# An LSTM on one core: the state of steps 0 to 6 handed on in one part of 128 units instead of two of 64

## The edit

In steps 0 to 6 (`raw`, and `now < RAW - 1` on ScalarE) the cell state's add, its tanh, the scaled state and the transpose are each one operation over 128 columns in place of two over 64. Each raises its semaphore by 2 at its end, so the counts that others wait for are unchanged. Step 7 and all later ones keep the two parts. TensorE's program is not changed.

```diff
--- before.py
+++ after.py
@@ -358,10 +358,16 @@
                 act.activation(o_act[:, u, :].rearrange("p (a x) -> p x a", a=M),
                                bank[:, 2 * P:3 * P].rearrange("p (x a) -> p x a", a=M), ACT.Sigmoid,
                                scale=back).then_inc(o_ready, 1)
-                for f in range(PARTS):
-                    act.wait_ge(c_ready, PARTS * now + f + 1)
-                    act.activation(of_blocks(tc[:, u, :], f), of_units(c[:, u, :], f), ACT.Tanh)\
-                       .then_inc(tc_ready, 1)
+                if known(i) and now < RAW - 1:
+                    act.wait_ge(c_ready, PARTS * now + PARTS)
+                    act.activation(tc[:, u, :].rearrange("p (a x) -> p x a", a=M),
+                                   c[:, u, :].rearrange("p (x a) -> p x a", a=M), ACT.Tanh)\
+                       .then_inc(tc_ready, PARTS)
+                else:
+                    for f in range(PARTS):
+                        act.wait_ge(c_ready, PARTS * now + f + 1)
+                        act.activation(of_blocks(tc[:, u, :], f), of_units(c[:, u, :], f), ACT.Tanh)\
+                           .then_inc(tc_ready, 1)
                 seed(i, s + PB)
                 if known(i) and now == T - EARLY - 1:
                     move_if(T - 3)
@@ -571,23 +577,27 @@
                 nc.vector.tensor_tensor(out=ig[:, :], in0=if_act[:, u, 0, :], in1=g_act[:, u, :],
                                         op=ALU.mult).then_inc(ig_ready, 1)
                 dve.wait_ge(ig_ready, now + 1)
-                for f in range(PARTS):
-                    nc.vector.tensor_tensor(out=of_units(c[:, u, :], f), in0=of_units(fc[:, :], f),
-                                            in1=of_units(ig[:, :], f), op=ALU.add).then_inc(c_ready, 1)
+                if raw:
+                    nc.vector.tensor_tensor(out=c[:, u, :], in0=fc[:, :], in1=ig[:, :],
+                                            op=ALU.add).then_inc(c_ready, PARTS)
+                else:
+                    for f in range(PARTS):
+                        nc.vector.tensor_tensor(out=of_units(c[:, u, :], f), in0=of_units(fc[:, :], f),
+                                                in1=of_units(ig[:, :], f), op=ALU.add).then_inc(c_ready, 1)
                 if not last and r == CH - 1:
                     dve.wait_ge(step_scales_ready, chunk_of(i, k) + 2)
-                for f in range(PARTS):
+                if raw:
+                    dve.wait_ge(tc_ready, PARTS * now + PARTS)
+                    nc.vector.scalar_tensor_tensor(
+                        out=h_full[:, :], in0=tc[:, u, :], scalar=to_h, in1=o_act[:, u, :],
+                        op0=ALU.mult, op1=ALU.mult).then_inc(h_hi_ready, PARTS)
+                    dve.wait_ge(h_hi_ready, PARTS * now + PARTS)
+                    nc.vector.transpose(hT_full[:, 1 - u, :, :].rearrange("p m b -> p (m b)"),
+                                        h_full[:, :]).then_inc(hT_hi_ready, PARTS)
+                for f in range(0 if raw else PARTS):
                     mine = slice(CW * f, CW * f + CW)
                     dve.wait_ge(tc_ready, PARTS * now + f + 1)
-                    if raw:
-                        nc.vector.scalar_tensor_tensor(
-                            out=h_full[:, mine], in0=tc[:, u, mine], scalar=to_h,
-                            in1=o_act[:, u, mine], op0=ALU.mult, op1=ALU.mult).then_inc(h_hi_ready, 1)
-                        dve.wait_ge(h_hi_ready, PARTS * now + f + 1)
-                        nc.vector.transpose(
-                            hT_full[:, 1 - u, MW * f:MW * f + MW, :].rearrange("p m b -> p (m b)"),
-                            h_full[:, mine]).then_inc(hT_hi_ready, 1)
-                    elif not last:
+                    if not last:
                         nc.vector.scalar_tensor_tensor(
                             out=h_part[:, HI, mine], in0=tc[:, u, mine], scalar=to_h,
                             in1=o_act[:, u, mine], op0=ALU.mult, op1=ALU.mult).then_inc(h_hi_ready, 1)
```

## What the kernel has to compute

```python
def step(carry, xw_t):
    prev_h, prev_c = carry
    a = xw_t + prev_h @ Wh                 # Wh: 512 x 2048
    i = jax.nn.sigmoid(a[:, :Hdim])
    f = jax.nn.sigmoid(a[:, Hdim:2 * Hdim])
    o = jax.nn.sigmoid(a[:, 2 * Hdim:3 * Hdim])
    g = jnp.tanh(a[:, 3 * Hdim:])
    next_c = f * prev_c + i * g
    next_h = o * jnp.tanh(next_c)
    return ((next_h, next_c), next_h)

xW = jnp.einsum('ntd,dg->ntg', x, Wx) + b  # x: 32 x 128 x 512
c0 = jnp.zeros_like(h0)                    # h0: 32 x 512
_, hs = jax.lax.scan(step, (h0, c0), jnp.swapaxes(xW, 0, 1))
return x + jnp.swapaxes(hs, 0, 1)
```

## Baseline

| what | value |
| --- | --- |
| time, median of 3 (lowest to highest) | 699.38 us (699.29 to 699.59) |
| time of the profiled execution | 699.65 us |
| span in its profile | 697.9 us |
| TensorE matmul busy | 689.7 us (99%) |
| VectorE busy | 503.3 us (72%) |
| ScalarE busy | 326.5 us (47%) |
| granted TensorE clock over the span | 1.0 |
| chain that ended last | TensorE 93%, DMA 3%, VectorE 2%, ScalarE 1% |

### One profiled run, no edit

How to read it: one execution, slowest core, us unless ns; L and a number is a source line. 1 busy time by engine, 2 the same in 40 slices (tenths; PEclk the granted TensorE clock), 3 DMA queues, 4 the chain that set the end, 5 groups by cost and what they waited for, 6 DMA issues and landing times.

```text
span 697.9 us, 30537 instructions
## 1 busy us (share of the span) xinstructions
PE 689.7 (99%) x12391; PEld 327.3 (47%) x12391; DVE 503.3 (72%) x1865; ACT 326.5 (47%) x863; POOL 13.5 (2%) x40
## 2 busy tenths in 40 slices
PE   8999999999999999999999999999999999999997
PEld 2333444444444444444444444444444444444445
DVE  3889877777677777776777776777767777777665
ACT  4877444444443443544444444444444344354442
POOL 0000000000000000000000000000000000000000
PEclk9999999999999999999999999999999999999999
DMA  8711211011111011111011111101111101111100
GB/s 307 255 41 39 48 44 30 23 40 45 45 45 35 23 32 45 45 45 40 24 26 45 45 45 45 27 23 41 45 45 45 35 23 32 45 30 30 31 15 18
DMA packets 56870, 33.92 MB, mean 49 GB/s; under 512 B 6417, under 2 KB 55697, under 8 KB 55953
## 3 DMA queue, kind: packets, MB, share of 16 engines
q1 hardware_dynamic: 56464, 33.48, 17.6%
q10 hardware_dynamic: 386, 0.17, 0.1%
HBM read 25.24 MB, written 8.39 MB: 48 GB/s over the span
## 4 chain that ended last, share of the span: by engine, by line
PE 93%; DMA 3%; DVE 2%; SPq 1%; ACT 1%; issue 0%; DVEq 0%; ACTq 0%
PE gates L679 45%; PE gates L686 43%; DMA wh_raw<-in_L_cond_Wh_dram 3%; PE gates L700 3%; PE gates L723 1%; DVE wh_part L447 1%; PE gates L800 1%; SPq L215 0%; SPq L247 0%; ACT tc L363 0%; SPq L242 0%; ACT if_act L352 0%; SPq L249 0%; DVE ig L571 0%; DVE hT_full L587 0%
## 5 line engine op out<-in xcount | busy, mean ns | idle before, releaser
L679 PE MATMUL gates<-wx_part,x_part 128*32 128x512 f16 x5952 | 342.7, 379 | 0.0
L686 PE MATMUL gates<-wh_part,hT 128*32 128x512 f16 x5616 | 323.5, 379 | 0.3 <-DVE hT L606 0.3
L679 PEld LDWEIGHTS gates<-wx_part,x_part 128*32 128x32 f16 x5952 | 160.1, 97 | 163.9 <-issue 4.3
L686 PEld LDWEIGHTS gates<-wh_part,hT 128*32 128x32 f16 x5616 | 143.0, 97 | 160.7 <-DVE hT L595 33.2
L352 ACT ACTIVATE if_act<-gates,unscale 128x256 f32<-128x256 f32 x128 | 60.5, 473 | 326.6 <-PE gates L686 307.4
L569 DVE TENSOR_TENSOR fc<-if_act,c 128x128 f32<-128x128 f32 x128 | 37.3, 292 | 121.8 <-ACT if_act L352 121.8
L591 DVE SCALAR_TENSOR_TENSOR h_part<-tc,h_scale,o_act 128x64 f16<-128x64 f32 x240 | 63.7, 266 | 30.4 <-ACT tc L363 30.1
L332 ACT ACTIVATE gates<-bias_units,seed_scale 128x512 f32<-128x512 f32 x124 | 83.3, 672 | 0.0
L363 ACT ACTIVATE tc<-c 128x64 f32<-128x64 f32 x256 | 60.1, 309 | 30.7 <-DVE c L575 30.7
L595 DVE STREAM_TRANSPOSE hT<-h_part 128x64 f16<-128x64 f16 x240 | 58.9, 245 | 8.3
L358 ACT ACTIVATE o_act<-gates,unscale 128x128 f32<-128x128 f32 x128 | 62.9, 491 | 0.0
(11 more groups left out here) (70 smaller groups left out, 203.6 us busy)
## 6 DMA issues: line engine op xcount, KB each, us to landing
x_res<-in_x_dram SPq DMA_DIRECT2D x128, 64.0 KB, 2.0
x_raw<-in_x_dram SPq DMA_DIRECT2D x126, 64.0 KB, 2.0
out_dram<-out_buf SPq DMA_DIRECT2D x124, 64.0 KB, 1.6
wx_raw<-in_L_cond_Wx_dram SPq DMA_DIRECT2D x4, 1024.0 KB, 9.2
wh_raw<-in_L_cond_Wh_dram SPq DMA_DIRECT2D x3, 1024.0 KB, 14.4
wh_raw<-in_L_cond_Wh_dram SPq DMA_DIRECT2D x2, 512.0 KB, 17.6
out_dram<-out_buf SPq DMA_DIRECT2D x4, 48.0 KB, 2.3
x_raw<-in_x_dram ACTq DMA_DIRECT2D x2, 64.0 KB, 3.7
```

Source lines behind the costliest of these rows:

```text
L679: last = nc.tensor.matmul(gates[Q * j:Q * j + Q, s % PB, :], x_part[:, a, s % CH, m, :], unit_block(wx_part, b, m, j), start=False, stop=F ...
L686: last = nc.tensor.matmul(gates[Q * j:Q * j + Q, s % PB, :], hT[:, s % 2, a, m, :], unit_block(wh_part, b, m, j), start=False, stop=stop, ...
```

## A guess before measuring

The prediction took TensorE's wait for the transposed state as the bound in steps 0 to 6: 0.31 us a step, 2.2 us over seven, less about 0.2 and 0.1 us absorbed, about +1.8 us, 701.2 us (700.3 to 702.3).

## Timing with the edit

The kernel needs nearly the same time, 0.48% more.

The changed kernel took 702.88 us (702.59 to 703.13, 4 runs) against 699.41 us of the kernel before in the same call: a ratio of 1.0048, with a 95% interval of 1.0037 to 1.0060, so it is slower by about 3.5 us. Timed once more beside the experiments it stood at 1.0061 (1.0048 to 1.0075).

A forecast was written before the change was run, and what follows sets the result against it.

The forecast's parts named there:

- the four links grow only by the length of their operations: Steps 0 to 6, add to transpose: longer operations alone add 0.31 us a step, 2.2 us over seven steps.
- The claim that TensorE has no slack here: Steps 0 to 6: the chain is as long as the product of x, so delay moves TensorE nearly one for one.
- The 0.3 us that VectorE was to give back: VectorE finishes a step's state sooner; late weight conversion, as in step 1, absorbs about 0.2 us, steps 4 and 7 0.1 more.
- The way to the other side: Links grow some 0.05 us each, late steps absorb 0.3 us: about +1.1 us, 700.5 us; chance within 0.2% 0.30.

## Review

### Why the prediction was wrong in size

The forecast was slower by 1.8 us, because the first usable state comes later in seven steps and nothing gives that back. The kernel became slower by 3.5 us (702.88 against 699.41 us, ratio 1.0048, 1.0037 to 1.0060). The direction and the path were right; the sum lacked a term as large as the one that it had.

- **The main cause.** In a step the chain from ScalarE's first gate operation to TensorE's load of the state grew from 2.32 to 2.91 us, and this growth has two parts of nearly equal size. The four operations of 128 columns (the cell state's add, its tanh, the scaled state, the transpose) take 0.32 us longer than the first halves of 64 columns did. Each of them also raises its semaphore by 2, which puts 0.26 to 0.28 us more into the gaps of a step. With the wide operations kept and the increments made 1, the stretch from step 0's first gate operation to the load behind step 7 took 46.86 us in place of 48.69, and the kernel 701.07 us where the change took 703.84 us in the same call, and 702.88 us when it was first timed. With the halves kept and the increments made 2, the stretch took 46.97 us in place of 44.97, and the kernel 701.42 us against 699.33 us. So of the 3.72 us by which the change made the stretch longer, 1.83 us go with the increments and 1.89 us with the width.

- **The step that failed: the four links grow only by the length of their operations.** The links are the four operations, from the cell state's add to the transpose. The forecast put 0.31 us on them: add 0.07, tanh 0.11, scaled product 0.07, transpose 0.06. The trace after shows 0.07, 0.12, 0.07 and 0.06, so those terms were right to 0.01 us. What was not priced was the `PARTS` in `then_inc(..., PARTS)`. In the changed kernel's chain of waits an instruction of the sequencer, EVENT_SEMAPHORE, stands ahead of each of the four, with 17 ns (ScalarE) or 21 ns (VectorE) of its own and some 0.04 us of issue behind it, where the kernel before has 0.02 us of issue in all.

- **The count of instructions says the same.** The change takes out 28 operations and the profile has only one instruction less (30,536 against 30,537). With increments by 1 it has 30,509, exactly 28 less. The 27 that came in are the 28 wide operations less one: in step 3 the scaled state waits for two semaphores and so had a wait of its own before. With the halves and increments by 2 it has 30,585, 48 more: 56 halves, less the seven second adds, which wait for nothing, less that same one. So the extra instruction comes where an operation both waits and raises a semaphore by 2: its wait becomes an instruction of its own. It fits all three counts, and the trace of the changed kernel has seven EVENT_SEMAPHORE at each of the four waits; with increments by 1 only the one of step 3 is left. What inside the chip or the compiler makes it so is not shown.

- **What the skill says beside it.** The Trainium skill, "Trainium Kernel Development and Optimization", Key Constraints, has compute semaphores increment by 1; here increments by 2 work, and cost 0.06 to 0.08 us each where the operation also waits. The Trainium skill, "Perfetto Trace Analysis", Identifying Dependency Chains, says that EventSemaphore instructions may be inserted ahead of an instruction that waits on several engines. The trace agrees for the scaled state of step 3, which waits for one semaphore of ScalarE and one that VectorE raised itself, and which in the kernel before started 0.42 us after the tanh where that of step 2 started 0.36 us after it. The trace of the changed kernel shows such an instruction also ahead of operations that wait for one semaphore and raise one by 2.

- **The claim that TensorE has no slack here was right.** The forecast held that the chain is as long as the product of x beside it. TensorE's wait at the weight load of step 2 grew from 0.30 to 0.88 us, 0.58 us, for a chain that grew from 2.32 to 2.91 us. With increments by 1 it was 0.60 us, for 2.63 us. The delay passes one for one.

- **The 0.3 us that VectorE was to give back came, but not for the reason given.** Seven times the 0.58 us by which an undisturbed step grew would be 4.1 us, and the stretch from step 0 to behind step 7 grew by 3.72 us, so steps that were longer before gave up 0.34 us: 0.22 us of it in step 1, the rest in steps 3 and 4. In step 1 the forget product started 0.78 us after the first gate operation before, since VectorE was still converting weights, and 0.50 us after it in the changed kernel. The forecast's reason was that VectorE is through with the state of a step 0.1 to 0.2 us sooner. It was through later: its next operation, h without the scale, started 2.64 us after the first gate operation of step 2 before and 2.78 us after it in the changed kernel (2.50 us with increments by 1). VectorE had caught up because the whole step of TensorE had become 0.57 us longer (6.03 us from step 0's first gate operation to step 1's before, 6.60 us after). So the sum of this term is in part luck. Step 7, which the forecast also had absorbing some, is 2.40 us in both (71.36 to 73.76, and 74.56 to 76.96). The clock was granted in full throughout, as forecast.

- **The way to the other side**, by which the time would hardly have moved, asked for links that grow by 0.05 us each. They grew by 0.15 us on average (0.08 us without the increments), and even without the increments the kernel was slower by 1.7 us (1.0024, 1.0014 to 1.0035).

With 0.27 us more a step, the forecast's own sum would have been 1.8 + 1.9 = 3.7 us.

### What to carry to other kernels

When a change merges parts and keeps the count of its semaphores by raising them in larger steps, price the step as well: here a wait and an increment by 2 on one operation cost 0.06 to 0.08 us, four times in a chain of 2.3 us. Give the semaphore a count by 1 and let the waits reckon the value: the kernel with the wide operations and counts by 1 has 30,509 instructions, exactly the 28 merged operations fewer, so the reckoning added none. Even so it took 1.7 us more than the kernel before, which is what the two parts are worth here. And look at the count of instructions in the profile against the diff: 28 operations fewer and one instruction fewer means that 27 came in, before any time is looked at.

### What the runs showed of the hardware that was not expected

- An operation that waits for a semaphore and raises one by 2 is preceded by an EVENT_SEMAPHORE instruction in its engine's sequencer, 21 ns long on VectorE and 17 ns on ScalarE, and starts 0.06 to 0.08 us later than the same operation with an increment by 1.
- The transpose of float32 from dense columns took 311 ns for 128 x 128, as the float16 one, and 245 ns for 128 x 64; the strided tanh of 128 took 428 ns from SBUF where the strided sigmoid of the same shape took 495 ns from PSUM (means over the first steps, 28 to 78 us).
